# Turning the columns of negated maxima into a row: four small SBUF-to-SBUF DMAs per unit instead of TensorE products and ScalarE

## The edit

The maxima are taken negated and in 32-bit floats, into two tiles `negmax` used in turn. SyncE issues one DMA for each of the four columns as soon as it is there; each moves 128 elements of 4 bytes, one from each partition, into a quarter of row 0 of `tl`. The residual `tl` is formed from `TB` and `th` ahead of the maxima instead of behind the copied row, and row 0 of it is then overwritten by the DMAs. The first score product of a unit waits for the 4 DMAs of that unit. The products with the negated identity and ScalarE's copy of the row are gone.

```diff
@@ -108,7 +108,6 @@
 
         K = sb("K", [P, C_END])
         ident = K[:, C_ID:C_ID + P]
-        negident = sb("negident", [P, P], BF16)
         tri = sb("tri", [P, P], BF16)
         ones = sb("ones", [P, P], BF16)
         rows = sb("rows", [ROW_END, P])
@@ -158,7 +157,7 @@
         th = [sb(f"th{i}", [P, S], F32R) for i in range(2)]
         tl = [sb(f"tl{i}", [P, S], F32R) for i in range(2)]
         val = [sb(f"val{i}", [P, NC, P + 1]) for i in range(4)]
-        mcol = sb("mcol", [P, NC], BF16)
+        negmax = [sb(f"negmax{i}", [P, NC]) for i in range(2)]
         prob = [sb(f"prob{i}", [P, S]) for i in range(NC)]
         rsum = sb("rsum", [P, NC])
 
@@ -212,8 +211,8 @@
             sem, "stats_ready mv_ready veps_ready rstd_ready z_ready".split())
         zt_ready, zt_copied, zhi_ready, zlo_ready = map(sem, "zt_ready zt_copied zhi_ready zlo_ready".split())
         v_ready, v_copied, t_ready, th_ready = map(sem, "v_ready v_copied t_ready th_ready".split())
-        sa_ready, max_ready, inj_ready, row_ready, tl_ready = map(
-            sem, "sa_ready max_ready inj_ready row_ready tl_ready".split())
+        sa_ready, max_ready, tl_ready = map(sem, "sa_ready max_ready tl_ready".split())
+        row_landed = [sem("row_landed_even"), sem("row_landed_odd")]
         sc_ready, exp_done, av_done, rsum_ready, x_updated = map(
             sem, "sc_ready exp_done av_done rsum_ready x_updated".split())
 
@@ -316,6 +315,14 @@
 
                     sp.wait_ge(x_ready, j + 1)
                     sp.dma_start(X[:, 1:H, j, :], X[:, 0:1, j, :].to_broadcast([P, H - 1, S])).then_inc(x_copied[j], 16)
+                nxt = unit(g, j, 1)
+                if nxt:
+
+                    t = nxt[1] % 2
+                    for c in range(NC):
+                        at_least(sp, max_ready, NC * nxt[2] + c + 1)
+                        sp.dma_start(tl[t][0:1, c * P:(c + 1) * P].bitcast(F32),
+                                     negmax[t][:, c:c + 1]).then_inc(row_landed[t], 16)
 
             sp.dma_start(mask_b[:, :], mask.rearrange("b s -> (b s)").unsqueeze(0).to_broadcast([P, B * S])).then_inc(ld_mask, 16)
             load_pair(0)
@@ -351,6 +358,7 @@
                 at_least(pe, exp_done, NC * n + kc - 1)
                 if kc == 0:
                     at_least(pe, tl_ready, n + 1)
+                    at_least(pe, row_landed[b % 2], 16 * NC * (g * (B // 2) + b // 2 + 1))
                 ks = slice(kc * P, (kc + 1) * P)
                 o = SC[kc % 2][:, :]
                 pe.matmul(o, zh[b][:, ks], th[b % 2][:, :], start=True, stop=False)
@@ -407,15 +415,6 @@
                 pe.matmul(TB[:, :], g_hi[:, :], zh[b][:, :], start=True, stop=False)
                 pe.matmul(TB[:, :], g_hi[:, :], zl[b][:, :], start=False, stop=False)
                 pe.matmul(TB[:, :], g_lo[:, :], zh[b][:, :], start=False, stop=True).then_inc(t_ready, 1)
-
-            def inject(u):
-
-                g, b, n = u
-                at_least(pe, max_ready, NC * (n + 1))
-                for c in range(NC):
-                    mm = pe.matmul(TB[0:1, c * P:(c + 1) * P], mcol[:, c:c + 1], negident[:, :],
-                                   start=False, stop=True, skip_group_check=True)
-                mm.then_inc(inj_ready, 1)
 
             def fold_1(gw, n2):
 
@@ -480,7 +479,6 @@
                     at_least(pe, v_copied, gw * B - 1)
                     fold_1(gw, nxt2)
                 if now: scores(now, 2)
-                if nxt: inject(nxt)
                 if nxt2:
                     if j == 1 and gw is not None:
                         at_least(pe, w1_copied, g + 2)
@@ -662,11 +660,6 @@
                 if j == 1 and gw is not None:
                     copy_fold_1(gw)
                 if now: exps(now, 2)
-                if nxt:
-
-                    at_least(act, inj_ready, nxt[2] + 1)
-                    act.activation(th[nxt[1] % 2][0:1, :], TB[0:1, :], ACT.Identity,
-                                   scale=some_key[0:1, nxt[1]:nxt[1] + 1]).then_inc(row_ready, 1)
                 if last_pair(g) and j == 3:
                     experts_high(2)
                     experts_high(3)
@@ -790,8 +783,7 @@
             dve.wait_ge(ld_times, 32)
             dve.tensor_scalar(mask_rows[:, :], mask_i[:, :], 0, NEG, ALU.is_equal, ALU.mult).then_inc(mask_rows_ready, 1)
             dve.wait_ge(ld_const, 16)
-            dve.tensor_copy(tri[:, :], K[:, C_TRI:C_TRI + P])
-            dve.tensor_scalar(negident[:, :], ident, -1.0, None, ALU.mult).then_inc(setup, 1)
+            dve.tensor_copy(tri[:, :], K[:, C_TRI:C_TRI + P]).then_inc(setup, 1)
 
             def some_keys():
 
@@ -841,12 +833,10 @@
             def maxima(u, c):
 
                 g, b, n = u
-                if c == 0:
-                    apart(dve, inj_ready, n)
                 apart(dve, sa_ready, NC * n + c + 1)
                 sa = SA[c % 2][:, :]
-                dve.tensor_tensor_reduce(out=sa, in0=sa, in1=key_mask[:, b, :], scale=1.0, scalar=-3e38,
-                                         op0=ALU.add, op1=ALU.max, accum_out=mcol[:, c:c + 1]).then_inc(max_ready, 1)
+                dve.tensor_tensor_reduce(out=sa, in0=sa, in1=key_mask[:, b, :], scale=-1.0, scalar=3e38,
+                                         op0=ALU.add, op1=ALU.min, accum_out=negmax[b % 2][:, c:c + 1]).then_inc(max_ready, 1)
 
             def row_stats(x, n, i):
 
@@ -866,6 +856,11 @@
                     low_weights(gw)
                 if isinstance(g, int) and (g, j) == (-1, 3):
                     dve.wait_ge(mask_ready, 1)
+                if nxt:
+                    at_least(dve, th_ready, nxt[2] + 1)
+                    t = nxt[1] % 2
+                    dve.scalar_tensor_tensor(out=tl[t][:, :], in0=TB[:, :], scalar=some_key[:, nxt[1]:nxt[1] + 1],
+                                             in1=th[t][:, :].bitcast(F32), op0=ALU.mult, op1=ALU.subtract).then_inc(tl_ready, 1)
                 if nxt: maxima(nxt, 0)
                 if nxt: maxima(nxt, 1)
                 if nxt: maxima(nxt, 2)
@@ -890,11 +885,6 @@
                     at_least(dve, zt_copied, nxt2[2] + 1)
                     dve.tensor_tensor(zl[nxt2[1]][:, :], zT[nxt2[1]][:, :], zh[nxt2[1]][:, :].bitcast(F32),
                                       ALU.subtract).then_inc(zlo_ready, 1)
-                if nxt:
-                    at_least(dve, row_ready, nxt[2] + 1)
-                    t = nxt[1] % 2
-                    dve.scalar_tensor_tensor(out=tl[t][:, :], in0=TB[:, :], scalar=some_key[:, nxt[1]:nxt[1] + 1],
-                                             in1=th[t][:, :].bitcast(F32), op0=ALU.mult, op1=ALU.subtract).then_inc(tl_ready, 1)
                 if nxt3:
                     at_least(dve, rstd_ready, nxt3[2] + 1)
                     at_least(dve, zt_ready, nxt3[2] - 1)
```

## What the kernel has to compute

```python
def _layernorm(x, g, b):
    mu = x.mean(-1, keepdims=True)
    var = x.var(-1, keepdims=True)
    return (x - mu) / jnp.sqrt(var + EPS) * g + b
...
enc_input = _time_encoding(event_times, D) + type_emb[event_types]     # (4, 512, 128)
scale = 1.0 / np.sqrt(D)
def run_head(hp):                        # H = 4 heads, each with L = 4 layers of its own
    wq, bq_, wk, bk_, wv, bv_, wo, bo_, g, b = hp
    x = enc_input
    for l in range(L):
        xn = _layernorm(x, g[l], b[l])
        q = xn @ wq[l] + bq_[l]
        k = xn @ wk[l] + bk_[l]
        v = xn @ wv[l] + bv_[l]
        scores = jnp.einsum('bqd,bkd->bqk', q, k) * scale
        scores = jnp.where(mask3 == 0, NEG_INF, scores)
        a = jax.nn.softmax(scores, axis=-1)
        o = jnp.einsum('bqk,bkd->bqd', a, v) @ wo[l] + bo_[l]
        x = x + o
    return x
heads = jax.vmap(run_head)(...)
h = _layernorm(heads.mean(0), final_scale, final_bias)
h = h + attention(_layernorm(h))         # softmax(x x^T) x
h = h + switch_ffn(_layernorm(h))        # 16 experts, top 1, with a capacity
```

## The kernel as it stood

| what | before |
|---|---|
| time, median of 3 runs | 794.79 us (794.66 to 795.33) |
| span of the profiled execution | 791.8 us |
| TensorE products busy | 767.9 us, 97% of the span |
| VectorE busy | 601.4 us, 76% |
| ScalarE busy | 439.4 us, 55% |
| granted TensorE clock, whole span | 1.000 |
| share of the chain that ended last: TensorE, VectorE | 89%, 9% |
| one unit, from its first score product to that of the next (396.12 to 406.08 us) | 9.96 us |
| residual `tl` on VectorE (L896), one | 0.75 us |
| copy of the row on ScalarE (L668), one | 0.66 us |
| DMA, mean over the span | 15 GB/s |

### Profiler output for the unedited kernel

One profiled execution on the slowest core, in us unless ns is written; L12 is line 12 of the kernel. 1 busy time (PEld: TensorE's weight loads), 2 busy tenths in 40 slices (PEclk: granted clock), 3 DMA queues, 4 the chain that ended last, 5 costly groups with the idle time before them and its releaser, 6 DMA issues.

```text
span 791.8 us, 17078 instructions
## 1 busy us (share of the span) xinstructions
PE 767.9 (97%) x5035; PEld 653.5 (83%) x5035; DVE 601.4 (76%) x2251; ACT 439.4 (55%) x783; POOL 141.6 (18%) x275
## 2 busy tenths in 40 slices
PE   4899999999999999999999999999999999989998
PEld 3688888888888888888888888888888888867886
DVE  7978777777777777777777777777777778886896
ACT  2365555555555555555556555555555555556752
POOL 4132211111111111111111111111111108131000
PEclk9999999999999999999999999999999999999999
DMA  6210000000000000000000000000000000000000
GB/s 195 87 47 14 2 15 0 13 0 13 0 13 0 13 0 13 0 13 0 13 0 13 0 13 0 13 0 10 3 1 13 0 0 1 1 1 1 15 20 20
DMA packets 14694, 11.49 MB, mean 15 GB/s; under 512 B 1648, under 2 KB 12464, under 8 KB 14512
## 3 DMA queue, kind: packets, MB, share of 16 engines
q1 hardware_dynamic: 14432, 10.71, 4.4%
q10 hardware_dynamic: 240, 0.52, 0.2%
HBM read 7.02 MB, written 1.05 MB: 10 GB/s over the span
## 4 chain that ended last, share of the span: by engine, by line
PE 89%; DVE 9%; issue 1%; POOL 1%; ACT 0%; DMA 0%; SPq 0%; DVEq 0%
PE bank L369 27%; PE bank L398 9%; PE bank L382 8%; PE bank L358 7%; PE bank L356 7%; PE bank L357 7%; PE bank L390 3%; PE bank L416 2%; PE bank L583 2%; PE bank L584 2%; PE bank L407 2%; PE bank L409 2%; PE bank L408 2%; PE bank L585 2%; PE bank L427 1%; DVE stats L854 1%
## 5 line engine op out<-in xcount | busy, mean ns | idle before, releaser
L369 PEld LDWEIGHTS bank<-val,prob 128*128 128x128 f32 x2048 | 257.9, 191 | 14.1 <-ACT prob L642 0.3
L848 DVE CUSTOM_DVE_ANT_0 bank<-bank,key_mask 128x512 f32<-128x512 f32 x256 | 173.9, 709 | 119.3 <-PE bank L382 119.0
L369 PE MATMUL bank<-val,prob 128*128 128x129 f32 x2048 | 259.3, 275 | 0.0
L642 ACT ACTIVATE prob<-bank,key_bias 128x512 f32<-128x512 f32 x256 | 175.9, 687 | 103.7 <-PE bank L358 94.6
L382 PE MATMUL bank<-zh,th 128*128 128x512 f32 x256 | 117.0, 487 | 1.5 <-ACT th L681 0.8
L356 PE MATMUL bank<-th,zh 128*128 128x512 f32 x256 | 108.8, 425 | 0.0
L681 ACT ACTIVATE th<-bank,some_key 128x512 fp32r<-128x512 f32 x64 | 44.0, 688 | 111.5 <-PE bank L409 111.5
L358 PE MATMUL bank<-th,zl 128*128 128x512 f32 x256 | 101.0, 395 | 0.0
L357 PE MATMUL bank<-tl,zh 128*128 128x512 f32 x256 | 100.6, 393 | 0.0
L1139 POOL TENSOR_TENSOR veps<-mv,eps_in 128x4 f32<-128x4 f32 x64 | 13.0, 203 | 461.4 <-DVE mv L859 461.4
L398 PE MATMUL bank<-wvo,zT 128*128 128x128 f32 x512 | 76.0, 293 | 1.2 <-ACT zT L660 1.2
(11 more groups left out here) (163 smaller groups left out, 1043.0 us busy)
## 6 DMA issues: line engine op xcount, KB each, us to landing
X<-X SPq DMA_DIRECT2D x4, 768.0 KB, 3.8
mask_b<-in_mask_BS_i SPq DMA_DIRECT2D x1, 1024.0 KB, 4.5
w_raw<-in_L_tok_Wq SPq DMA_DIRECT2D x16, 64.0 KB
w_raw<-in_L_tok_Wk SPq DMA_DIRECT2D x16, 64.0 KB
w_raw<-in_L_tok_Wv SPq DMA_DIRECT2D x16, 64.0 KB
w_raw<-in_L_tok_Wo SPq DMA_DIRECT2D x16, 64.0 KB
out_h<-acc_out SPq DMA_DIRECT2D x16, 64.0 KB, 1.5
ids_b<-in_x ACTq DMA_DIRECT2D x1, 256.0 KB, 3.4
```

The costliest lines, as they stand in the source:

```text
L369: mm = pe.matmul(OB[c // 2][:, c % 2, :], prob[kc][:, c * P:(c + 1) * P], val[b][:, kc, :], start=(kc == 0 and c % 2 == 0), stop=(kc == NC ...
L642: act.activation(prob[kc][:, :], SC[kc % 2][:, :], ACT.Exp, bias=key_bias[:, b * NC + kc:b * NC + kc + 1]).then_inc(exp_done, 1)
L848: dve.tensor_tensor_reduce(out=sa, in0=sa, in1=key_mask[:, b, :], scale=1.0, scalar=-3e38, op0=ALU.add, op1=ALU.max, accum_out=mcol[:, c:c ...
```

## Timing with the edit

The kernel now needs 3.0% less time.

The changed kernel takes 771.09 us (770.58 to 771.37, four runs) against 795.03 us, a ratio of 0.970 (95% interval 0.969 to 0.971). The profiled execution's span falls from 791.8 to 769.4 us.

A forecast was written before the change was run, and what follows sets the result against it. TensorE, busy for 97% of the span, was taken as the bound; 0.40 us saved in each of 64 units gives 25.6 us, with a little held back for other waits. Forecast 770 us, range 766 to 782.

The forecast's parts named there:

- the main cause: On TensorE, busy 97% of the span: a unit's four small products (0.38 us) and the wait ahead of them go.
- 0.40 us of each unit: TensorE, last score product to first value product: 0.63 us falls to the usual 0.23, saving 0.40 us a unit.
- The wait for the last maximum: TensorE's wait ahead of the four small products; it goes with them, counted within the 0.40 us saved a unit.
- 64 units: The 0.40 us saved on TensorE was counted for all 64 units, giving 25.6 us.
- nobody waits: Row DMAs: the last should land in 2 to 3 us, with 4.2 us of room before TensorE's products need it.
- VectorE only has its residual moved: VectorE is not the bound; the moved residual needs 0.75 us and fits in its 1.82 us wait for TensorE.
- The way to a slower kernel: Four DMAs queue, the last landing in about 6 us, 1.8 too late: 1.4 us a unit lost, near 885 us.
- ScalarE loses 0.66 us a unit: ScalarE is relieved of 0.66 us of work a unit, but is not the bound.

## Review

### Why the prediction came out right, and which of its steps missed

The forecast was 770 us, the time is 771.09. The direction and the main cause were right. That the total came out so close was luck: two terms of its sum missed by similar amounts, in opposite directions, 0.08 us a unit too little gained and 6.6 us lost at the start that it did not have.

The places in question: a unit has score products of 512 columns (L356 to L358 in the kernel before), and behind the third group of them come eight value products (L398). The four small products with the negated identity stood between these two.

*Main cause: TensorE's small products.* The four small products stood in the row of an engine that is busy 97% of the time. With four products of constants put back into the changed kernel, which wait for nothing, the kernel took 799.03 us; one unit takes 10.24 us, as before (10.25), against 9.77 without them: they are 0.47 of the 0.48 us that a unit gains.

*"0.40 us of each unit" was too small.* The step took the gap between the score product ahead and the value products behind, 0.63 us, less the usual 0.23. That gap did close. Missed was that the value products themselves become faster: with nothing between, their first weights load while the score product runs, and the next score product follows 0.81 instead of 0.91 us after their start. A unit gains 0.48 us. One product of constants alone already took back 0.30 us of it (788.57 us).

*"The wait for the last maximum" as part of the loss.* It has hardly a share of its own: the four products cost the same without it. With the wait alone put back, and no products behind it, the kernel took 778.24 us, 0.13 us a unit more than the changed one. It and the products lie over the same gap, so their prices do not add.

*"64 units" and "nobody waits" failed at the start.* In the steady units the rows land early, as forecast: 1.9 us from issue to landing, a little under the forecast 2 to 3, and 4.07 us from the last column to the products that need it (forecast 4.2). In the first unit TensorE waits 5.7 us, and the third unit is reached 6.6 us later than before: the first score product starts 5.4 us later, and behind the wait TensorE works at the slow pace, with score products 0.43 instead of 0.23 us apart, until 48.9 us. SyncE takes its instructions in order: the first unit's maxima are all there at 35.33 us, but the first row DMA is issued at 38.17, behind a copy that waits for the encoding of the last batch row. With the row DMAs put ahead of that copy the kernel took 764.17 us, 6.9 us less. This step was missing from the sum: the diff was read for what waits for the DMAs, and not for what the DMAs' issuer waits for.

*"VectorE only has its residual moved".* It fits, as forecast: it takes 0.75 us of the idle time ahead of the maxima, which falls from 1.82 to 0.50 us. But the move is what makes room for the DMAs. With the residual back in its old place, and the DMAs behind it, the kernel took 980.39 us.

*The way to a slower kernel.* Late rows were the right danger, and their price was set too low: each us of lateness was priced at one us (1.8 us late, less the 0.40 saved, 1.4 a unit). In the kernel with the residual back behind the maxima TensorE waited 2.2 us a unit (142.0 us over 64), and a unit took 3.25 us more than in the changed kernel; the granted clock, 1.000 in the changed kernel, fell to a mean of 0.929 as well. In the changed kernel such a wait occurred in the first unit alone; in the steady units some 2 us are to spare.

*"ScalarE loses 0.66 us a unit", which is not the bound.* The copy of the row was worth nothing that can be measured, as forecast: the kernel without that copy but with four products of constants has the unit time of before (10.24 against 10.25 us).

### What to carry to other kernels

On an engine that is full, a few small products can cost more than their own time: here 0.47 us a unit for four products that fill 0.31 us. They also broke the overlap of the weight loads with the products around them, so price the interval from the neighbour ahead to the neighbour's neighbour behind. Work that only has to arrive some microseconds later can go to small DMAs if the last one is issued with more room than its landing takes; look for what else in the kernel must come first (here the residual) to make that room. When an issuer that runs in order gets new work, read what stands ahead of it in its first rounds too, not only in the steady loop.

### What the runs showed of the hardware

- 128 elements of 4 bytes, one from each partition, into one row of another tile landed in 1.9 us, and kept the issuing queue for 0.47 us each; issued behind a copy of 768 KB one of them took 1.34 us to issue.
- A small product with a single column of bf16 weights started 0.32 us after a score product of 512 columns, where value products with fp32 weights start after 0.23; a wait that had been met made no difference to it (799.03 against 799.33 us). Whether the form of the weights or their type makes that gap was not tried.
- Waits of 2.2 us a unit on average were followed in some units by a lower granted clock (0.59 in a stretch of 4.15 us), and a unit grew by 3.25 us, more than the wait.
- Score products of 512 columns stood 0.43 us apart where the granted clock was 0.50, and 0.23 where it was 1.00.
